# Differential attention with routed experts: the ratio of two softmax sums by two one-column instructions instead of one of two columns

## What was changed

Where the groups of a pair have one head, the ratio is made by two instructions, one for each group, each on one column: t1 times -lam times 1/t2, with -lam and 1/t2 both given as pointer scalars (one number for each partition). The semaphore is raised by the second. Groups with two or four heads keep the single instruction.

```diff
                 dve.wait_ge(sums_inverted, K // 2 + 1)
-                nc.vector.scalar_tensor_tensor(ratio[:, pair, :, 0:heads], total1[:, qt % 2, g:g + 2, r:r + heads], neglam[:],
-                                               inv2[:, pair, :, 0:heads], ALU.mult, ALU.mult).then_inc(ratio_ready, 1)
+                if heads > 1:
+                    nc.vector.scalar_tensor_tensor(ratio[:, pair, :, 0:heads], total1[:, qt % 2, g:g + 2, r:r + heads], neglam[:],
+                                                   inv2[:, pair, :, 0:heads], ALU.mult, ALU.mult).then_inc(ratio_ready, 1)
+                else:
+                    for i in range(2):
+                        ins = nc.vector.tensor_scalar(ratio[:, pair, i, 0:1], total1[:, qt % 2, g + i, r:r + 1], neglam[:],
+                                                      inv2[:, pair, i, 0:1], ALU.mult, ALU.mult)
+                    ins.then_inc(ratio_ready, 1)
```

## What the kernel has to compute

```python
s1 = einsum('bhtd,bhsd->bhts', q1, k1) * scale + mask     # causal
s2 = einsum('bhtd,bhsd->bhts', q2, k2) * scale + mask
a1, a2 = softmax(s1), softmax(s2)
diff = a1 - lam * a2                                      # lam is one number
out = einsum('bhts,bhsd->bhtd', diff, v)
```

## Where the time went without the edit

| | |
|---|---|
| median of three runs | 762.28 us |
| span of the profiled execution | 758.0 us |
| VectorE (DVE) busy | 522.8 us, 69%, 1246 instructions |
| ScalarE (ACT) busy | 479.3 us, 63% |
| TensorE (PE) busy | 631.4 us, 83% |
| GpSimd (POOL) busy | 269.7 us, 36% |
| L1455, the ratio: two-column form | 64 instructions, 20.4 us |

### Its profile

How to read it: one execution, slowest core, us unless ns; L and a number is a source line. 1 busy time by engine, 2 the same in 40 slices (tenths; PEclk the granted TensorE clock), 3 DMA queues, 4 the chain that set the end, 5 groups by cost and what they waited for, 6 DMA issues and landing times. The chain is left out here.

```text
span 758.0 us, 14532 instructions
## 1 busy us (share of the span) xinstructions
PE 631.4 (83%) x4778; PEld 428.1 (56%) x4778; DVE 522.8 (69%) x1246; ACT 479.3 (63%) x1460; POOL 269.7 (36%) x388
## 2 busy tenths in 40 slices
PE   6657787798787999968799966789976989999993
PEld 3324444464453466536445744554655479999992
DVE  2829999969699887869888977888762313434342
ACT  2558999898687779978777998687763311111110
POOL 0075451122586310436840100103002235666653
PEclk9877899999698999958989998999997899999997
DMA  4498057510012593000159670001000176877720
GB/s 144 113 353 242 22 120 116 114 24 0 1 29 50 127 180 70 2 0 1 29 119 163 98 242 1 1 29 36 1 29 1 54 268 220 303 264 247 253 71 0
DMA packets 54506, 78.42 MB, mean 103 GB/s; under 512 B 10231, under 2 KB 41725, under 8 KB 52608
## 3 DMA queue, kind: packets, MB, share of 16 engines
q1 hardware_dynamic: 45728, 64.50, 32.5%
q10 hardware_dynamic: 4880, 6.16, 2.7%
q0 software_dynamic: 3824, 6.83, 2.7%
HBM read 58.06 MB, written 22.15 MB: 106 GB/s over the span
## 5 line engine op out<-in xcount | busy, mean ns | idle before, releaser
L1218 ACT ACTIVATE w_exp<-banks_ps,mneg 128x256 f32<-128x256 f32 (+3 forms) x512 | 272.2, 566 | 29.8 <-DVE mneg L1438 27.4
L1438 DVE TENSOR_REDUCE mneg<-banks_ps 128x1 f32<-128x384 f32 (+3 forms) x352 | 213.4, 628 | 14.8 <-PE banks_ps L865 14.4
L863 PE MATMUL banks_ps<-w_exp 96*128 96x256 bf16 (+3 forms) x512 | 128.7, 320 | 60.0 <-ACT w_exp L1218 52.7
L863 PEld LDWEIGHTS banks_ps<-w_exp 96*128 96x128 bf16 x512 | 45.4, 102 | 134.9 <-ACT w_exp L1218 85.7
L1218 ACT ACTIVATION_READ_ACCUMULATOR w_exp<-banks_ps,mneg 128x1 f32 x512 | 121.3, 241 | 0.0
L1468 DVE SCALAR_TENSOR_TENSOR w_exp<-w_exp,ratio 128x128 f32<-128x128 f32 (+3 forms) x172 | 104.8, 635 | 2.1
L865 PE MATMUL banks_ps<-mask,identb 128*128 128x128 bf16 (+2 forms) x352 | 91.0, 258 | 0.0
L1078 PE MATMUL banks_ps<-tables,w_exp 128*128 128x128 f32 x736 | 85.9, 275 | 0.0
L1078 PEld LDWEIGHTS banks_ps<-tables,w_exp 128*128 128x128 f32 x736 | 84.1, 192 | 0.1
L884 PE MATMUL banks_ps<-ident,w_exp 128*128 128x128 f32 x429 | 73.1, 293 | 2.1 <-ACT logits L1179 1.1
L884 PEld LDWEIGHTS banks_ps<-ident,w_exp 128*128 128x128 f32 x429 | 53.2, 153 | 18.6 <-issue 9.6
(11 more groups left out here) (166 smaller groups left out, 1204.7 us busy)
## 6 DMA issues: line engine op xcount, KB each, us to landing
w_exp<-w_up_in SPq DMA_DIRECT2D x23, 1024.0 KB
w_exp<-q_parts SPq DMA_DIRECT2D x96, 128.0 KB, 7.3
slot_tokens<-x ACTq DMA_DIRECT2D x1, 4864.0 KB, 28.4
work<-x_in SPq DMA_DIRECT2D x8, 512.0 KB, 8.9
w_exp<-w_down_in SPq DMA_DIRECT2D x8, 512.0 KB, 8.7
q_parts<-w_exp SPq DMA_DIRECT2D x6, 512.0 KB
w_exp<-k_parts SPq DMA_DIRECT2D x18, 128.0 KB
gated_rows<-work SPq DMA_DIRECT2D x4, 512.0 KB, 6.8
```

The costliest lines, as they stand in the source:

```text
L863: nc.tensor.matmul(o[:, n], q_stack[0:KROWS, qt, (2 * g + s) * 4 + r + n, :], k_stack[0:KROWS, b % 2, 2 * g + s, 0:qt + 1, :], start=(n == ...
L1218: ins = nc.scalar.activation(probs[:, K % NPROB, s, n * w:(n + 1) * w], here[:, n * w:(n + 1) * w], ACT.Exp, bias=mneg[:, (2 * K + s) % 6, ...
L1438: nc.vector.tensor_reduce(out=mneg[:, (2 * K + s) % 6, 0:heads], in_=bank_of("bank", b, 2 * k + s)[:, 0:heads * w].rearrange("p (r k) -> p ...
```

## A guess before measuring

In the one-head tiles neither VectorE nor TensorE was taken as the sole limit, with half of VectorE's addition reaching the end. Half of 9.5 us less 1 us of relief, about 4 us, gave 765.8 us, range 761.0 to 770.5.

## On the chip

The kernel now needs 0.89% more time.

| | before | after |
|---|---|---|
| median | 762.17 us (760.48 to 762.99, 4 runs) | 768.78 us (767.0 to 770.47, 4 runs) |
| ratio | | 1.0089, 95% interval 1.0063 to 1.0115 |
| span of the profiled execution | 758.0 us | 767.3 us (its own time 769.11 us) |
| VectorE busy | 522.8 us | 533.1 us |
| TensorE, ScalarE, GpSimd busy | 631.4, 479.3, 269.7 us | 632.2, 479.3, 269.9 us |

The change costs 6.6 us. The profiled executions lie 9.3 us apart, more than the medians do: the span before, 758.0 us, with the 1.8 us that lie between span and time after, is shorter than any of the four timed runs before. Of the 9.3 us, 8.3 are there when the attention ends: the last two differences start at 560.26 us before and at 568.53 us after.

What follows compares the result with a forecast made beforehand.

Steps and rivals of the forecast that it cites:

- What bounds the kernel there: One-head attention tiles: neither VectorE (69.44 of 80 us) nor TensorE (72.60) alone the limit; about half of VectorE's addition reaches the end.
- What the pair costs: The two one-column ratio instructions: 0.35 to 0.4 us, 0.13 to 0.18 above the old one; 8 to 11 us over 64 pairs.
- an allowance for pointers: First new ratio instruction estimated at 0.2 to 0.25 us, against 154 ns with constants; 0.1 to 0.2 us more for the second.
- the holding beside GpSimd: Old ratio's mean 318 ns against 0.22 us undisturbed: 64 lose about 6 us to something, probably GpSimd working beside it.
- 1 us of relief: Gain counted if the new ratio escapes the holding, since the difference behind would meet the rest of the wait.
- The sum: Half of 9.5 us less 1 us, about 4 us added to the kernel; predicted time 765.8 us.
- The way to the other side: Ratio pair overlaps to the old one's cost, most of 6 us of holding gone, half from the path: 759.5 us.

## Review

### Why the prediction was right, with two sizes that were off

The main cause of the loss: a second VectorE instruction for each of 64 pairs of one-head groups, on an engine whose work in these tiles reaches the end by about two thirds. The pair of new instructions takes 0.45 us, and the difference behind it starts 0.47 us after the ratio did instead of 0.26 us, 13.4 us over 64 pairs. VectorE's busy time grew by 10.3 us and the kernel's median by 6.6 us, from 762.17 to 768.78 us. With the split kept but the old operation in both instructions it took 770.78 us. With one instruction of two pointer scalars for the pair (which takes the wrong divisor for the second group) the kernel took 763.55 us, level with before (ratio 0.9997 to 1.0040). With the old ratio kept and one further small instruction put behind the difference it took 768.41 us, and with one or three more ahead of the new pair 776.36 and 800.82 us. The loss follows VectorE's sum, not the place and not an accident of order.

- *What bounds the kernel there.* The prediction said that neither TensorE nor VectorE is alone the limit and took half of the addition to reach the end. The direction held; measured shares are 0.56 to 0.70 for additions of 10 to 20 us and 0.91 for 42 us. All lie above one half, but for the change alone the interval runs from 0.47 to 0.85, so half is not shown to be wrong there. Some of the rest falls into VectorE's idle time ahead of the inversion, 50.6 us before, 46.6 us after and 43.4 us with three instructions more; the profiled executions differ among themselves too much to add it up.
- *What the pair costs.* Forecast were 0.35 to 0.4 us for the pair, 0.13 to 0.18 us above the old ratio. This step was too small: 0.45 us, and 0.21 us more until the difference. It was sized from a one-column instruction with constants (154 ns) and an allowance for pointers, while the row with constants shows its neighbour starting 0.07 us later and the ones with two pointers follow each other by 0.19 us. With the old operation, which has one pointer scalar, a split pair took 0.34 us, between the 0.215 us of the single old ratio and the 0.45 us of the new pair.
- *What the holding beside GpSimd gives back.* The prediction saw that the old ratio lost about 6 us to something that holds it, named GpSimd as probable, and counted 1 us of relief, since the difference behind would meet the rest. Both halves of the mechanism are in the trace: at one place the ratio is held 2.24 us before, and the difference 2.16 us after. But the relief was mis-sized: 6.6 us of lengthening went from the ratio, 1.7 us came back at the differences and 1.0 us at a small router instruction that follows some of them, so VectorE got back about 4 us where 1 us was counted.
- *The sum.* The last two errors are of opposite sign and nearly cancel, which is luck. Forecast were 8 to 11 us of VectorE before the relief; measured 13.4 us before it by the starts of the difference (14.6 us by busy time) and 10.3 us of busy time after it. With a share of two thirds in place of half this gives 6.6 us instead of 4. Half of 9.5 us less 1 us, added to 762.28 us, is 766.0 us (766.5 us if the 1 us is halved too), so the stated 765.8 us lies a little below its own terms. It was 3.0 us low, and the range of 761.0 to 770.5 us held the time.
- *The way to the other side.* Two instructions that overlap to the cost of one and most of the holding gone, for 759.5 us. The holding left the ratio as that case had it, and about 4 us of 6 were really gone; the overlap did not come: the second instruction cost 0.19 us.

Why a one-column form escapes and the others don't: the rows show the old ratio with two tensors held 2.24 us, the one-tensor form of two columns held 2.24 us at the same place, and the one-tensor form of one column never over 269 ns in 128. Split into one column each, the old form with two tensors was held again (a mean of 311 ns over 128, 215 ns undisturbed). A one-tensor instruction of four columns, the router's gate, was held too (0.63 us against 0.16 us). The Trainium skill (SBUF — State Buffer, "SBUF: two separate sides") says that VectorE and GpSimd share a port pair that one of them locks for a whole instruction, and that VectorE needs it in a 2-port performance mode, or with two inputs in SBUF against a GpSimd instruction that reads SBUF. The Trainium skill's page VectorE: DVE Perf Modes, "Mode 2×_2P — use both read ports for one tensor", lets a tensor_scalar in SBUF enter a 2-port mode where the outermost dimension that isn't one is even, or odd and equal for source and destination. Two and four columns meet that, and one column has no such dimension. If a one-column form stays out of the mode, all these rows come out by these two sections of the Trainium skill as they did; that it does, and that the forms of two and four columns ran in the mode, is inferred from the rows and not shown by itself. Of the length of a hold the trace shows more than one instruction: the ratio of 2.24 us lasted over about three of the four GpSimd instructions beside it, which took 2.54 us together.

### What to carry to other kernels

A small VectorE instruction that is split pays its fixed part again, and pointer scalars are in that part: two one-column instructions with two pointers each took 0.45 us where one of two columns with one pointer took 0.215 us. Judge the price by the distance between the starts of such neighbours, not by the duration of one with constants, and judge what reaches the end by both the engine's idle time and who waits for it. A form that GpSimd doesn't hold is worth something only where the next instructions aren't held in its place, so look there first: at one place 2 us of holding left the ratio and the whole stretch grew shorter by 0.14 us only; over the whole kernel about 4 of 6.6 us were gained.

### What the runs showed of the hardware

- A tensor_scalar with one tensor was held beside GpSimd on two columns (2.24 us at one place, a mean of 371 ns over 64) and not on one column (mean 263 ns, at most 269 ns of 128; with those of the other experiments, 704 in four kernels, at most 271 ns). One column more changes whether an instruction can be held.
- Splitting a form that can be held doubled what it lost to GpSimd: 12.8 us of lengthening in 64 split pairs against 6.6 us in 64 single instructions, in one trace each; the differences behind the pairs took 1.7 us less. At one place the pair took 1.36 us and the difference behind it was held too, 1.18 us.
- Neighbouring one-column VectorE instructions start 0.07 us apart with constants (L1549 and L1550, from the timeline of the kernel before) and 0.19 us apart with two pointer scalars. With one pointer scalar and two tensors the second adds 0.13 us (a pair of 0.34 us against a single one of 0.215 us).

The timeline of the kernel before at the pair with constants:

```profile
342.62 0.15 DVE L1549 TENSOR_SCALAR mv<-mv 128x1 f32<-128x1 f32 x1
342.69 0.14 DVE L1550 TENSOR_SCALAR mv<-mv 128x1 f32<-128x1 f32 x1
```
